# The second sweep's chain at new positions in five in-order queues of a graph-network kernel, with two gates in other PSUM banks, softmax row quantities made once, and part of the state and the row norm on GpSimd

## Chip, cores and metric

The kernel runs on one core of one Trainium2 chip. The metric is the device time of one execution in microseconds (us).

## What is computed

The input is `x` (8192 x 64) and a sparse adjacency matrix `adj` (8192 x 8192, float32, about one element in a thousand is not zero, all values are zero or positive, the diagonal is filled). Two layers follow each other, each added to its input and normalised by row:

```python
def L0(x, A):
    Ax = A @ x
    return 1.0 - 0.1 * x - 0.01 * jnp.sum(x * Ax, axis=1, keepdims=True)

def gru(x, h, w_ih, w_hh, b_ih, b_hh):
    ir, iz, inn = jnp.split(x @ w_ih.T + b_ih, 3, axis=1)
    hr, hz, hn = jnp.split(h @ w_hh.T + b_hh, 3, axis=1)
    r, z = sigmoid(ir + hr), sigmoid(iz + hz)
    n = jnp.tanh(inn + r * hn)
    return (1 - z) * n + z * h

def L1(h, adj):
    A = adj - diag(adj)
    support = concat([(A > 0) @ h, (A < 0) @ h], axis=1)
    edge = gru(support, h, *edge_weights)
    hw = h @ W_gat
    e_plus = leaky_relu(concat([(A > 0) @ hw, (A < 0) @ hw], axis=1) @ a, 0.2)
    att = softmax(where(A > 0, e_plus, -9e15 or e_minus), axis=1)
    node = gru((att * A) @ hw, h, *node_weights)
    return diag(adj)[:, None] * edge + diag(adj)[:, None] * node

x = layernorm(x + L0(x, adj))
x = layernorm(x + L1(x, adj))
```

The logit depends on the row alone, so a row's softmax has two values only: one for each of its `count` positive elements and one for its `N - count` zeros.

## The kernel before

The matrix is read in blocks of 512 rows (k = 0 to 15) by windows of 2048 columns. Such a unit is 4 MB in SBUF; three regions of a ring hold three units. A unit is four steps. In each step VectorE turns 2048 columns of the region in place in 32x32 squares (`turn`, L912), ScalarE makes a mask of signs of them and sums it (`scan`, L522), and TensorE multiplies, first the turned matrix (`products`), then the mask (`masked`).

There are two sweeps. The first, steps 0 to 255, makes A @ x for all rows and h = layernorm(x + L0) window by window, and whatever products with h it can have already. The second, steps 256 to 415, makes the products with h that are left, in the order k = 0, 12, 1, 13, 2, 14, 3, 15, 4, 8, 5, 9, 6, 10, 7, 11. After its products (L726, L743) each block of 512 rows has a chain of small work, the finals of layer 1, on all five engines:

- `lows` (ScalarE) copies halves of the sums out of PSUM; `add_saved` (GpSimd) adds what the first sweep had stored, for k >= 4; `add_sums` (VectorE) adds the rest.
- `logits` (TensorE), `softmax` (VectorE), `exps` (ScalarE), `probability` (VectorE), `widen` (GpSimd, L444), `spread` (TensorE, L818), `scale` (VectorE, L1031).
- `rows_of_h` (ScalarE), `turn_h` (TensorE, L761), `keep_turned_h` (ScalarE), `gate_of_h` (TensorE, L825).
- `gates_r_in` (TensorE, L834 to L838), `reset_gate` (ScalarE, tanh of r and `hn`), `reset` (VectorE), `gate_z` (TensorE, L843), `update_gate` (ScalarE, tanh of z, then of the candidate n, L607), `update` (VectorE, L1054 to L1057), `turn_back` (TensorE, L850).
- `row_norm` (VectorE), `row_root` (GpSimd, L453), `result` (VectorE), `store` (GpSimd, L458).

Each engine's program is one loop over steps n, and its queue is strictly in order: first the step's sweep work, then the chain operations whose block has its `chain` step c at n minus a fixed distance. c is 273, 283, ..., 423, one block every ten steps. So the place of an operation in a queue is written out by hand:

```python
        if block := plan.by_chain.get(n - 6):
            scale(block)
```

VectorE and the others may be at different n at the same time; only semaphores tie them. ScalarE's mask of step n waits for TensorE's `masked` of step n - 2 and for the turn of step n. A region is asked for anew by ScalarE two steps after its unit ends, and SyncE and ScalarE load two quarters of the unit each. The unit on the diagonal has its diagonal zeroed by GpSimd first (`drop_diagonal`, L416), at the step ahead of it.

The chain uses PSUM banks 4 to 7: GATE_R, GATE_IN, GATE_HN, STATE. Gate z follows gate r into bank GATE_R; the state turned back to rows follows the turned h in STATE. The tail is what is left of the loops after step 415, up to c + 15 of the last block. A second program on all engines runs only if a negative element was found; here it does not run.

Of the kernel before, what the change touches and what calls it, by code (L numbers as in the profile page):

```python
# [5 lines left out]
P = 128  # L6
# [6 lines left out]
NEG_INF = -9000000000000000.0  # L13
F_CONST, B_CONST, R_CONST = 1.0, 0.1, 0.01
# [21 lines left out]

MASKED, COUNTS, SMALL, TURN = 4, 5, 6, 7
GATE_R, GATE_IN, GATE_HN, STATE = 4, 5, 6, 7

# [34 lines left out]
class Plan:  # L74
# [3 lines left out]
    def __init__(self, N):  # L78
# [21 lines left out]
        self.tail = at + 16  # L100
# [26 lines left out]
def build_gnn(nc, x, adj, w_gat, a_gat, w_ih_e, w_hh_e, b_ih_e, b_hh_e, w_ih_n, w_hh_n, b_ih_n, b_hh_n, out):  # L127
# [27 lines left out]
    with stack:  # L155
# [34 lines left out]
        v["pcount"] = put("pcount", [P, NB], F32)  # L190
# [33 lines left out]
        for name in ("consts ident_made ones32_made two_made not_ident_made power_made pick_made "  # L224
# [7 lines left out]
                     "tanh_r h_part new_input tanh_z new_state state turned_back y_read y_added y_variance "  # L232
                     "y_rstd result stored soft_chain gru_chain y_chain misses missed flag_made asked").split():
# [115 lines left out]
def gpsimd_program(pool, v):  # L349
# [95 lines left out]

    def window_root(w):
        pool.wait_ge(v["s_variance"], w + 1)
        gp.tensor_tensor(out=v["lsum"][:, 3, :], in0=v["lsum"][:, 2, :], in1=v["power"][:, :],
                         op=ALU.pow).then_inc(v["s_rstd"], 1)

    def row_root(block):
        pool.wait_ge(v["s_y_variance"], block.i + 1)
        gp.tensor_tensor(out=v["ls"][:, 3, :], in0=v["ls"][:, 2, :], in1=v["power"][:, 0:4],  # L453
                         op=ALU.pow).then_inc(v["s_y_rstd"], 1)

    def store(block):
        pool.wait_ge(v["s_result"], block.i + 1)
# [4 lines left out]
    for n in range(plan.tail):  # L462
# [12 lines left out]
        block = plan.by_chain.get(n + 2)  # L475
        if block and block.k >= 4:
            load_saved(block)
        block = plan.by_chain.get(n)
        if block and block.k >= 4:
            add_saved(block)  # L480
        if block := plan.by_chain.get(n - 4):
            widen(block)
        if block := plan.by_chain.get(n - 13):
            row_root(block)
        if block := plan.by_chain.get(n - 14):
            store(block)
# [11 lines left out]
def scalar_program(act, v):  # L498
# [81 lines left out]
    def exps(block):  # L580
        act.wait_ge(v["s_logits"], block.i + 1)
        sc.activation(v["co"][:, 4, :, 0:2], v["co"][:, 3, :, 0:2], ACT.Exp).then_inc(v["s_exps"], 1)  # L582
# [7 lines left out]

    def reset_gate(block):
        act.wait_ge(v["s_gate_hn"], block.i + 1)
        act.wait_ge(v["s_gate_r"], block.i + 1)
        if block.i:
            act.wait_ge(v["s_state"], block.i)
            act.wait_ge(v["s_new_state"], block.i)
        sc.activation(v["tr"], wide_bank(v, GATE_R), ACT.Tanh, bias=v["brz"][:, 0:1],
                      scale=0.5).then_inc(v["s_tanh_r"], 1)
        sc.activation(v["hn"], wide_bank(v, GATE_HN), ACT.Identity, bias=v["bhn"][:, 0:1],
                      scale=0.5).then_inc(v["s_h_part"], 1)  # L600

    def update_gate(block):
        act.wait_ge(v["s_gate_z"], block.i + 1)
        sc.activation(v["tz"], wide_bank(v, GATE_R), ACT.Tanh, bias=v["brz"][:, 1:2],
                      scale=0.5).then_inc(v["s_tanh_z"], 1)
        act.wait_ge(v["s_new_input"], block.i + 1)
        sc.activation(v["nn"], v["hn"], ACT.Tanh, bias=v["bias"][:, 0, 2:3]).then_inc(v["s_new_state"], 1)  # L607

    for n in range(plan.tail):
# [14 lines left out]
        if block := plan.by_chain.get(n + 1):  # L624
            rows_of_h(block)
        if block := plan.by_chain.get(n):
            lows(block)
        if block := plan.by_chain.get(n - 3):
            exps(block)
        if block := plan.by_chain.get(n - 5):  # L630
            keep_turned_h(block)
        if block := plan.by_chain.get(n - 8):
            reset_gate(block)
        if block := plan.by_chain.get(n - 10):
            update_gate(block)
# [29 lines left out]
def tensor_program(pe, v):  # L665
# [175 lines left out]
    def gate_z(block):  # L841
        pe.wait_ge(v["s_tanh_r"], block.i + 1)
        mm(ps[LO, GATE_R, :], v["w_edge"][:, 1, :], v["sums"][:, :], start=True, stop=True, skip_group_check=True)  # L843
        mm(ps[HI, GATE_R, :], v["w_node"][:, 1, :], v["wsum"], start=True, stop=True,
# [774 lines left out]
```

## Time and profile before

| | |
|---|---|
| median of 3 runs | 1732.44 us (1725.27 to 1735.82) |
| the profiled execution | 1730.38 us |
| its span, first to last instruction | 1728.7 us |
| mean granted clock of TensorE | 0.959 |
| TensorE busy | 1532.3 us (89%) |
| VectorE busy | 1174.7 us (68%) |
| ScalarE busy | 1152.7 us (67%) |
| GpSimd busy | 119.4 us (7%) |
| DMA | 450.46 MB, mean 261 GB/s |

Shares are averages over stages that differ: the first sweep, the second sweep with its chains, and the tail. The profiled execution takes 1.7 us more than its span. A clock of 1.0 is TensorE's full speed.

### The profile page before, as it was taken

Reading aid. Unit: us, or ns where it says so; the run is one execution under the profiler, and the core shown is the slowest. Engines: PE = TensorE matmul, PEld = TensorE weight load, DVE = VectorE, ACT = ScalarE, POOL = GpSimd, SP = SyncE. Lnnn points to the kernel's source line nnn. Section 1 sums busy time; section 2 is a strip of 40 time slices with the busy share of each in tenths; the row PEclk is TensorE's granted clock in tenths of the full one; section 3 lists DMA queues with packets and bytes.
Section 4 is the critical chain, followed back from the end, with each engine's and each line's share of the span. In section 5 each row is a group of like instructions: output and inputs, shape, how many; then the busy total and the mean of one; then the engine's idle time right before and its main releaser. Section 6 shows DMA issues by size and latency. Waiting matters only on the chain.

```text
span 1728.7 us, 18818 instructions
## 1 busy us (share of the span) xinstructions
PE 1532.3 (89%) x7182; PEld 640.9 (37%) x7182; DVE 1174.7 (68%) x1039; ACT 1152.7 (67%) x1307; POOL 119.4 (7%) x157
## 2 busy tenths in 40 slices
PE   0888878999899999999999989888888888988874
PEld 0222223333344444444444434333333333433332
DVE  3577887777757656656447397777777777777753
ACT  0867658887678788788878757655565555556550
POOL 2000000000000000000000000101010111111110
PEclk9999999999999999999999999999999999899985
DMA  9999999999969889677777689776777677676600
GB/s 274 272 360 350 357 345 302 354 333 338 320 206 309 289 263 326 221 241 246 262 231 245 230 277 329 239 263 222 265 237 266 219 261 240 225 261 224 202 9 7
DMA packets 240271, 450.46 MB, mean 261 GB/s; under 512 B 24497, under 2 KB 24513, under 8 KB 240177
## 3 DMA queue, kind: packets, MB, share of 16 engines
q1 hardware_dynamic: 122256, 219.20, 39.4%
q10 hardware_dynamic: 114048, 219.17, 38.0%
q0 software_dynamic: 3872, 10.85, 2.0%
q8 instruction: 58, 0.95, 0.2%
q14 instruction: 37, 0.30, 0.1%
HBM read 443.94 MB, written 5.24 MB: 260 GB/s over the span
## 4 chain that ended last, share of the span: by engine, by line
PE 60%; DVE 16%; DMA 10%; issue 5%; ACT 5%; ACTq 3%; POOL 1%; DVEq 0%; SPq 0%
PE ps L715 20%; PE ps L726 10%; DMA ring<-in_adj 10%; PE ps L743 10%; PE ps L722 7%; DVE ring L912 7%; PE ps L754 3%; ACTq L303 2%; PE ps L761 2%; ACTq L294 1%; ACT mask L522 1%; PE ps L850 1%; PE ps L825 1%; ACT xn L568 1%; PE ps L799 1%
## 5 line engine op out<-in xcount | busy, mean ns | idle before, releaser
L912 DVE STREAM_TRANSPOSE ring<-ring 128x2048 f32<-128x2048 f32 x416 | 929.9, 2283 | 140.3 <-DMA ring<-in_adj 127.6
L522 ACT ACTIVATE mask<-ring 128x2048 fp32r<-128x2048 uint32 x256 | 489.2, 1911 | 244.9 <-DVE ring L912 185.6
L726 PE MATMUL ps<-ring,xh 128*64 128x512 f32 x1280 | 327.7, 635 | 71.6 <-DVE ring L912 71.6
L519 ACT ACTIVATE signs<-ring 128x2048 bf16<-128x2048 f32 x160 | 305.8, 1912 | 112.7 <-DVE ring L912 84.9
L722 PE MATMUL ps<-ring,xh 128*64 128x512 f32 x1280 | 324.2, 629 | 35.7 <-DVE ring L912 33.3
L715 PE MATMUL ps<-ring,xh 128*128 128x512 f32 x744 | 348.2, 610 | 0.0
L743 PE MATMUL ps<-mask,parts 128*128 128x512 f32 x1024 | 335.4, 449 | 0.4
L743 PEld LDWEIGHTS ps<-mask,parts 128*128 128x128 f32 x1024 | 180.8, 189 | 168.2 <-issue 138.4
L715 PEld LDWEIGHTS ps<-ring,xh 128*128 128x128 f32 x744 | 134.6, 191 | 163.8 <-issue 162.8
L528 ACT ACTIVATE junk<-ring 128x2048 bf16<-128x2048 f32 x96 | 182.0, 1896 | 0.0
L726 PEld LDWEIGHTS ps<-ring,xh 128*64 128x64 f32 x1280 | 80.3, 140 | 230.0 <-issue 142.0
L722 PEld LDWEIGHTS ps<-ring,xh 128*64 128x64 f32 x1280 | 80.0, 140 | 172.2 <-issue 121.2
L921 DVE TENSOR_TENSOR weighed<-ps,xT 64x512 f32<-64x512 f32 x32 | 21.9, 684 | 140.2 <-PE ps L715 139.7
L754 PE MATMUL ps<-signs,ones 128*32 128x512 bf16 x640 | 66.7, 398 | 3.2 <-ACT count L544 0.7
L582 ACT ACTIVATE co<-co 128x8 f32<-128x8 f32 x16 | 3.4, 211 | 89.1 <-DVE co L1012 89.1
L754 PEld LDWEIGHTS ps<-signs,ones 128*32 128x32 bf16 x640 | 17.7, 93 | 119.0 <-ACT signs L519 68.4
L378 POOL DMA_DIRECT2D xn<-in_x x16 | 12.2, 765 | 687.2 <-PE ps L761 687.2
L522 ACT ACTIVATION_READ_ACCUMULATOR mask<-ring 128x1 f32 x256 | 47.9, 187 | 0.0
L1054 DVE TENSOR_TENSOR xh<-ps,xh 128x512 f32<-128x512 f32 x16 | 11.1, 692 | 49.1 <-ACT xh L607 49.1
L761 PEld LDWEIGHTS ps<-ident,xn 128*64 128x64 f32 x512 | 34.7, 154 | 24.4 <-issue 24.4
L754 PE MATMUL ps<-mask,ones 128*32 128x512 bf16 x384 | 39.3, 399 | 0.0
L1031 DVE TENSOR_TENSOR xh<-ps,xh 64x512 f32<-64x512 f32 x16 | 11.1, 694 | 39.6 <-PE ps L818 39.6
(163 smaller groups left out, 939.5 us busy)
## 6 DMA issues: line engine op xcount, KB each, us to landing
ring<-in_adj SPq DMA_DIRECT2D x208, 1024.0 KB, 13.1
ring<-in_adj ACTq DMA_DIRECT2D x208, 1024.0 KB, 13.7
partial_sums<-sav POOLq DMA_DIRECT2D x12, 256.0 KB, 7.0
sav<-partial_sums POOLq DMA_DIRECT2D x12, 256.0 KB, 6.9
xn<-in_x POOLq DMA_DIRECT2D x16, 128.0 KB, 6.4
out<-yo POOLq DMA_DIRECT2D x16, 128.0 KB, 2.8
xh<-in_x SPq DMA_DIRECT2D x8, 128.0 KB, 18.8
xh<-in_x ACTq DMA_DIRECT2D x8, 128.0 KB, 19.9
```

The source lines that it names most:

```text
L303: eng.dma_start(v["xh"][Q * g:Q * g + Q, CPW * w:CPW * w + CPW, 0, :], v["x"][WIN * w + BANK * g:WIN * w + BANK * g + BANK, :].rearrange(" ...
L519: sc.activation(v["signs"][n % 2][:, :, :].rearrange(chunked, i=Q), at, ACT.Sign, accum_out=v["sign_sum"][:, column:column + 1]).then_inc( ...
L522: sc.activation(v["mask"][:, n % 2, :, :].rearrange(chunked, i=Q), at.bitcast(U32), ACT.Sign, accum_out=v["seen"][:, column:column + 1]).t ...
L528: sc.activation(v["junk"][:, :].rearrange("p (f c i) -> p f c i", f=RB, i=Q), at, ACT.Sign, accum_out=v["sign_sum"][:, column:column + 1]) ...
L715: last = mm(ps[:, bank, :], both[:, c, :], rhs, start=False, stop=end and i == CPS - 1, skip_group_check=True)
L722: last = mm(o, xh[:, c, 0, :], rhs, start=step.opens and i < 2, stop=end and i >= CPS - 2, skip_group_check=True)
L726: last = mm(o, xh[:, c, 1, :], rhs, start=step.opens and i < 2, stop=end and i >= CPS - 2, skip_group_check=True)
L743: last = mm(ps[:, bank, :], parts[:, c, :], v["mask"][:, n % 2, i, :], start=step.opens_masked and i == 0, stop=end and i == CPS - 1, skip ...
L754: last = mm(ps[Q * i:Q * i + Q, COUNTS, :], v["ones32"][:, :], marks, start=step.opens, stop=end, skip_group_check=True, tile_position=(0, ...
L761: last = mm(ps[half, bank, P * a:P * a + P], rows[:, a, :], ident[:], start=True, stop=True, skip_group_check=True)
L912: ve.transpose(square, square).then_inc(v["s_turned"], 1)
L921: ve.tensor_tensor(out=v["weighed"][half, :], in0=ps[half, o, :], in1=v["xT"][half, k % 2, :], op=ALU.mult).then_inc(v["s_weighed"], 1)
```

## The change

1. Every stage of the chain gets a new distance from c in its engine's queue, and some another order within one n. Distances before and after:

| engine | operation: before -> after |
|---|---|
| TensorE | logits 2 -> 3, turn_h 4, spread 5 -> 7, gate_of_h 6 -> 8, gates_r_in 7 -> 9, gate_z 9 -> 10, turn_back 12 -> 15 |
| VectorE | add_sums 1 -> 5, softmax 3 -> 7, probability 4 -> 9, scale 6 -> 11, reset 9 -> 14, update 11 -> state_part 16, row_norm 13 -> read_back 19, row_sum 21, square_sum 23 |
| ScalarE | lows 0 -> 1, rows_of_h -1 -> 2, exps 3 -> 6, keep_turned_h 5 -> 7, hn copied 8 -> 10, reset_gate 8 -> 11, update_gate 10 -> 12, candidate 10 -> 13 |
| GpSimd | load_saved -2 -> 2, add_saved 0 -> 5, widen 4 -> 10, update_share 15, new_state 17, add_rows 20, row_mean 22, row_root 13 -> 24, store 14 -> 24 |

2. Gate z goes to bank GATE_HN and the state turned back to bank GATE_R.
3. `prepare` makes N - count and a cap of the logit for all rows once, at step 267; the softmax has 8 small operations per block instead of 15.
4. The state's share, product and sum, and the row norm except for its two sums, are made by GpSimd.

The diff, cut to its core:

```diff
+GATE_Z, BACK = GATE_HN, GATE_R
-        self.tail = at + 16
+        self.tail = at + 25
# GpSimd
+    def update_share(block):
+        pool.wait_ge(v["s_tanh_z"], block.i + 1)
+        gp.tensor_scalar(v["tz"], v["tz"], 0.5, 0.5, ALU.mult, ALU.add).then_inc(v["s_z_made"], 1)
+    def new_state(block):
+        i = block.i
+        pool.wait_ge(v["s_state_part"], i + 1)
+        pool.wait_ge(v["s_z_made"], i + 1)
+        gp.tensor_tensor(out=v["tr"], in0=v["tr"], in1=v["tz"], op=ALU.mult).then_inc(v["s_state_chain"], 1)
+        pool.wait_ge(v["s_state_chain"], i + 1)
+        if i:
+            pool.wait_ge(v["s_turned_back"], i)
+        gp.tensor_tensor(out=v["state"][:, :].rearrange("p (c d) -> p c d", d=D), in0=v["tr"], in1=v["nn"],
+                         op=ALU.add).then_inc(v["s_state"], 1)
+    def add_rows(block):
+        i = block.i
+        pool.wait_ge(v["s_y_read"], i + 1)
+        pool.wait_ge(v["s_h_rows"], 4 * (i + 1))
+        gp.tensor_tensor(out=v["y"][:, :, :], in0=v["y"][:, :, :], in1=v["xn"][:, i % 2, :, :],
+                         op=ALU.add).then_inc(v["s_y_added"], 1)
+    def row_mean(block):
+        pool.wait_ge(v["s_y_sum"], i + 1)
+        chain.after(gp.tensor_scalar(ls[:, 1, :], ls[:, 0, :], 1.0 / D, None, ALU.mult))
+        chain.after(gp.tensor_tensor(out=y[:, :, :], in0=y[:, :, :], in1=ls[:, 1, :].unsqueeze(2).to_broadcast(rows),
+                                     op=ALU.subtract))
+        gp.tensor_tensor(out=v["ysq"][:, :, :], in0=y[:, :, :], in1=y[:, :, :], op=ALU.mult).then_inc(v["s_y_squared"], 1)
     def row_root(block):
...
+        pool.wait_ge(v["s_y_square_sum"], i + 1)
+        chain.after(gp.tensor_scalar(ls[:, 2, :], ls[:, 0, :], 1.0 / D, EPS, ALU.mult, ALU.add))
+        chain.after(gp.tensor_tensor(out=ls[:, 3, :], in0=ls[:, 2, :], in1=v["power"][:, 0:4], op=ALU.pow))
+        if i:
+            pool.wait_ge(v["s_stored"], 16 * i)
+        chain.after(gp.tensor_tensor(out=v["yo"][:, :, :], in0=y[:, :, :],
+                                     in1=ls[:, 3, :].unsqueeze(2).to_broadcast(rows), op=ALU.mult))
# ScalarE
     def exps(block):
-        act.wait_ge(v["s_logits"], block.i + 1)
+        act.wait_ge(v["s_logits"], 2 * (block.i + 1))
...
+    def keep_gate_of_h(block):
+        act.wait_ge(v["s_gate_hn"], block.i + 1)
+        if block.i:
+            act.wait_ge(v["s_new_state"], block.i)
+        sc.activation(v["hn"], wide_bank(v, GATE_HN), ACT.Identity, bias=v["bhn"][:, 0:1],
+                      scale=0.5).then_inc(v["s_h_part"], 1)
# TensorE
     def logits(block):
-            pe.wait_ge(v["s_h_part"], block.i)
+            pe.wait_ge(v["s_tanh_z"], block.i)
     def turn_h(block):
-            pe.wait_ge(v["s_y_read"], block.i)
+            pe.wait_ge(v["s_state_part"], block.i)
     def gates_r_in(block):
-            pe.wait_ge(v["s_tanh_z"], block.i)
+            pe.wait_ge(v["s_y_read"], block.i)
     def gate_z(block):
-        pe.wait_ge(v["s_tanh_r"], block.i + 1)
-        mm(ps[LO, GATE_R, :], v["w_edge"][:, 1, :], v["sums"][:, :], start=True, stop=True, skip_group_check=True)
+        pe.wait_ge(v["s_h_part"], block.i + 1)
+        mm(ps[LO, GATE_Z, :], v["w_edge"][:, 1, :], v["sums"][:, :], start=True, stop=True, skip_group_check=True)
# VectorE
+    def prepare():
+        dve.wait_ge(v["s_counts_read"], plan.K)
+        count = v["cz"][:, :, 0]
+        ve.tensor_scalar(v["cz"][:, :, 1], count, -1.0, float(v["N"]), ALU.mult, ALU.add).then_inc(v["s_prepared"], 1)
+        ve.tensor_scalar(v["cap"][:, :], count, 0.0, BIG, ALU.is_gt, ALU.mult).then_inc(v["s_prepared"], 1)
+        dve.wait_ge(v["s_prepared"], 2)
+        ve.tensor_scalar(v["cap"][:, :], v["cap"][:, :], 12.0 * NEG_INF, None, ALU.add).then_inc(v["s_prepared"], 1)
     def softmax(block):
+        ve.tensor_tensor(out=logit, in0=ps[:, GATE_HN, 0:4], in1=v["cap"][:, 4 * k:4 * k + 4],
+                         op=ALU.min).then_inc(v["s_logits_kept"], 1)
...
+        if i:
+            dve.wait_ge(v["s_exps"], i)
+        ve.scalar_tensor_tensor(out=co[:, 3, :, 0], in0=co[:, 0, :, 0], scalar=NEG_INF, in1=co[:, 0, :, 0],
+                                op0=ALU.max, op1=ALU.subtract).then_inc(v["s_logits"], 1)
+    def state_part(block):
+        dve.wait_ge(v["s_new_state"], i + 1)
+        dve.wait_ge(v["s_h_turned"], i + 1)
+        ve.tensor_tensor(out=v["tr"], in0=wide_bank(v, STATE), in1=v["nn"], op=ALU.subtract).then_inc(v["s_state_part"], 1)
+    def read_back(block):
+        dve.wait_ge(v["s_turned_back"], i + 1)
+        if i:
+            dve.wait_ge(v["s_y_chain"], YN * i)
...
+    def row_sum(block):
+        dve.wait_ge(v["s_y_added"], block.i + 1)
+        ve.tensor_reduce(v["ls"][:, 0, :], v["y"][:, :, :], AX, ALU.add).then_inc(v["s_y_sum"], 1)
+    def square_sum(block):
+        dve.wait_ge(v["s_y_squared"], block.i + 1)
+        ve.tensor_reduce(v["ls"][:, 0, :], v["ysq"][:, :, :], AX, ALU.add).then_inc(v["s_y_square_sum"], 1)
```

## Rows read from the trace of the kernel before

**Rows 1.** Stretches: length, busy us (x instructions) per engine, clock, DMA share, GB/s
```profile
600.00:1000.00 400.00, 399.86 (x1704) 182.91 (x1704) 228.72 (x130) 319.27 (x339) 9.86 (x11) 1.00 0.76 252
1042.00:1662.00 620.00, 552.88 (x2454) 239.40 (x2452) 471.41 (x582) 374.31 (x465) 66.97 (x76) 0.96 0.72 238
1662.00:1729.00 67.00, 31.35 (x128) 16.37 (x124) 25.63 (x79) 11.55 (x22) 8.01 (x10) 0.61 0.04 11
```

**Rows 2.** Waits, 1042 to 1662 us: total us, times, longest us
```profile
PEld ps L726 <- DVE ring L912: 80.7, 32, 4.9
...
DVE xh L1054 <- ACT xh L607: 45.3, 14, 3.3
```

**Rows 3.** Order of time, TensorE, 1100 to 1146 us: start, us, instructions, idle before
```profile
1101.71 1.94 PE L726 MATMUL ps<-ring,xh 128*64 128x512 f32 x8
...
1105.58 1.94 PE L726 MATMUL ps<-ring,xh 128*64 128x512 f32 x8
...
1109.62 1.94 PE L726 MATMUL ps<-ring,xh 128*64 128x512 f32 x8
...
1114.48 1.94 PE L726 MATMUL ps<-ring,xh 128*64 128x512 f32 x8
...
1117.47 1.94 PE L726 MATMUL ps<-ring,xh 128*64 128x512 f32 x8
...
1121.34 1.94 PE L726 MATMUL ps<-ring,xh 128*64 128x512 f32 x8
...
1124.33 1.94 PE L726 MATMUL ps<-ring,xh 128*64 128x512 f32 x8
...
1128.83 1.94 PE L726 MATMUL ps<-ring,xh 128*64 128x512 f32 x8 [1.43 <-DVE ring L912]
...
1133.69 1.94 PE L726 MATMUL ps<-ring,xh 128*64 128x512 f32 x8
...
1140.13 3.46 PE L726 MATMUL ps<-ring,xh 128*64 128x512 f32 x8 [3.37 <-DVE ring L912]
```

**Rows 4.** Order of time, TensorE, around the first block's h turn
```profile
1054.18 1.94 PE L726 MATMUL ps<-ring,xh 128*64 128x512 f32 x8 [0.18 <-DVE ring L912]
...
1058.04 1.94 PE L726 MATMUL ps<-ring,xh 128*64 128x512 f32 x8
```

**Rows 5.** Order of time, GpSimd, 1040 to 1660 us
```profile
1055.05 0.40 POOL L444 COPY prob<-co 128x256 f32<-128x256 f32 x1 [9.95 <-DVE co L1026]
...
1355.14 1.25 POOL L416 TENSOR_TENSOR ring<-ring,not_ident 128x512 f32<-128x512 f32 x1
...
1629.70 0.40 POOL L444 COPY prob<-co 128x256 f32<-128x256 f32 x1 [4.12 <-DVE co L1026]
```

**Rows 6.** DMA issues of SyncE, 1042 to 1662 us: KB, us to landing
```profile
ring<-in_adj SPq DMA_DIRECT2D x66, 1024.0 KB, 12.6
```

**Rows 7.** Groups, 1042 to 1662 us: busy us, mean ns, idle before
```profile
L522 ACT ACTIVATE mask<-ring 128x2048 fp32r<-128x2048 uint32 x142 | 271.6, 1912 | 163.8 <-DVE ring L912 151.1 <-PE ps L743 12.1
...
L437 POOL TENSOR_TENSOR lows<-lows,sav 128x512 f32<-128x512 f32 x11 | 13.9, 1268 | 245.9 <-ACT lows L578 245.9
...
L1057 DVE SCALAR_TENSOR_TENSOR state<-xh 128x512 f32<-128x512 f32 x14 | 9.7, 692 | 0.5
```

**Rows 8.** Order of time, VectorE, 1350 to 1360 us
```profile
1352.95 0.43 DVE L1079 TENSOR_TENSOR ysq<-y 128x256 f32<-128x256 f32 x1
...
1355.18 1.25 DVE L1010 TENSOR_SCALAR co<-co 128x4 f32<-128x4 f32 x1
1356.46 0.17 DVE L1011 TENSOR_TENSOR co<-co 128x4 f32<-128x4 f32 x1
...
1356.94 2.31 DVE L912 STREAM_TRANSPOSE ring<-ring 128x2048 f32<-128x2048 f32 x1
```

**Rows 9.** Order of time, all engines, in the tail
```profile
1664.91 1.17 PE L743 MATMUL ps<-mask,parts 128*128 128x512 f32 x4
...
1685.59 0.69 DVE L989 TENSOR_TENSOR xh<-ps,lows 64x512 f32<-64x512 f32 x1
```

More of the change, by code:

```diff
@@ L13 @@
 NEG_INF = -9000000000000000.0
+BIG = 3.0e38
 F_CONST, B_CONST, R_CONST = 1.0, 0.1, 0.01
@@ L231, in build_gnn @@
                      "probs h_turned h_kept spread scaled gate_hn gate_r gate_in gate_z "
-                     "tanh_r h_part new_input tanh_z new_state state turned_back y_read y_added y_variance "
-                     "y_rstd result stored soft_chain gru_chain y_chain misses missed flag_made asked").split():
+                     "tanh_r h_part reset_part new_input tanh_z z_made new_state state_part state turned_back y_read y_added y_sum y_squared y_square_sum "
+                     "stored prepared soft_chain state_chain y_chain misses missed flag_made asked").split():
             v["s_" + name] = sem(name)
@@ L849, in turn_back @@
         for a in range(4):
-            last = mm(ps[:, STATE, D * a:D * a + D], v["state"][:, P * a:P * a + P], v["two"][:, :],
+            last = mm(ps[:, BACK, D * a:D * a + D], v["state"][:, P * a:P * a + P], v["two"][:, :],
                       start=True, stop=True, skip_group_check=True)
@@ L868, in tensor_program @@
             outer_sums(block)
[L869 removed]
+        if block := plan.by_chain.get(n - 15):
+            turn_back(block)
+        if block := plan.by_chain.get(n - 10):
+            gate_z(block)
+        if block := plan.by_chain.get(n - 3):
             logits(block)
[L871 to L872 removed]
         if block := plan.by_chain.get(n - 4):
             turn_h(block)
[L875 removed]
+        if block := plan.by_chain.get(n - 7):
             spread(block)
[L877 removed]
+        if block := plan.by_chain.get(n - 8):
             gate_of_h(block)
[L879 removed]
+        if block := plan.by_chain.get(n - 9):
             gates_r_in(block)
[L881 to L883 removed]
+        if n == plan.chains[-1].chain + 11:
             missed()
@@ L1032, in scale @@
                          op=ALU.mult).then_inc(v["s_scaled"], 1)
-    GRU = 3
     def reset(block):
         i = block.i
-        chain = Chain(dve, v["s_gru_chain"], GRU * i)
         dve.wait_ge(v["s_tanh_r"], i + 1)
         dve.wait_ge(v["s_h_part"], i + 1)
+        ve.scalar_tensor_tensor(out=v["hn"], in0=v["tr"], scalar=1.0, in1=v["hn"], op0=ALU.add,
+                                op1=ALU.mult).then_inc(v["s_reset_part"], 1)
+        dve.wait_ge(v["s_reset_part"], i + 1)
         dve.wait_ge(v["s_gate_in"], i + 1)
-        chain.after(ve.scalar_tensor_tensor(out=v["hn"], in0=v["tr"], scalar=1.0, in1=v["hn"],
-                                            op0=ALU.add, op1=ALU.mult))
@@ L1141, in vector_program @@
             split_low(block.k // 4)
-        if block := plan.by_chain.get(n - 13):
-            row_norm(block)
+        if n == plan.first_steps + 11:
+            prepare()
         if block := plan.by_chain.get(n - 14):
-            result(block)
+            reset(block)
+        if block := plan.by_chain.get(n - 16):
+            state_part(block)
+        if block := plan.by_chain.get(n - 5):
+            add_sums(block)
+        if block := plan.by_chain.get(n - 7):
+            softmax(block)
+        if block := plan.by_chain.get(n - 9):
+            probability(block)
         if block := plan.by_chain.get(n - 11):
-            update(block)
-        if block := plan.by_chain.get(n - 9):
-            reset(block)
-        if block := plan.by_chain.get(n - 6):
             scale(block)
-        if block := plan.by_chain.get(n - 4):
-            probability(block)
-        if block := plan.by_chain.get(n - 3):
-            softmax(block)
-        if block := plan.by_chain.get(n - 1):
-            add_sums(block)
-        if n == plan.chains[-1].chain + 2:
+        if block := plan.by_chain.get(n - 19):
+            read_back(block)
+        if block := plan.by_chain.get(n - 21):
+            row_sum(block)
+        if block := plan.by_chain.get(n - 23):
+            square_sum(block)
+        if n == plan.chains[-1].chain + 8:
             compare()
-        if n == plan.chains[-1].chain + 5:
+        if n == plan.chains[-1].chain + 17:
             judge()
```

147 lines of the change are left out of this document (57 added, 90 removed).

## The prediction, made before the changed kernel was run

> **What bounds the kernel now.** I read the table of stretches first [rows 1]. In the middle of the first sweep (600 to 1000 us) TensorE is busy 399.86 of 400 us at full clock: nothing done to the chain of the second sweep can help there. From 1042 to 1662 us, the second sweep with its blocks' chains, TensorE is busy 552.88 of 620 us at a clock of 0.96, VectorE 471.41, ScalarE 374.31, GpSimd 66.97. After 1662 us follows a tail of 67 us in which no engine is busy half the time and the clock is 0.61. So two stretches can change, the 620 us and the 67 us.
>
> Next the waits of the 620 us [rows 2]. TensorE's loads wait 80.7 us for VectorE's transposes. VectorE in turn waits for chain work of others; the longest sum is 45.3 us for the candidate state's tanh. No wait of its transposes for a DMA is among the rows of this stretch. So VectorE is the late one, through its waits and not through being full: it is queued behind the chain, and while it stands there it transposes nothing.
>
> The size comes from TensorE's order of time [rows 3]. A step without chain work takes 1124.33 - 1121.34 = 2.99 us from one L726 to the next. The starts give what each chain operation adds: spread 3.87 - 2.99 = 0.88, gate of h 1.05, gates r and in 1.87, gate z 0.88, logits with turn back 1.87. The h turn adds 3.86 - 2.99 = 0.87 [rows 4]. Ten steps and one block's chain are therefore 29.9 + 7.4 = 37.3 us of TensorE. The real period is (1629.70 - 1055.05)/13 = 44.2 us, from the first and the last of fourteen probability copies [rows 5]. The missing 6.9 us are two stalls per block, 1.43 and 3.37 us at the head of L726, their weight loads ahead of them, and the slow clock after the long one: the eight matmuls behind it take 3.46 instead of 1.94 us [rows 3].
>
> **The change, part by part.**
>
> *Spreading.* Every stage moves, and not equally: logits, softmax, exp, probability, spread, scale, gates, reset stood at c+2, 3, 3, 4, 5, 6, 7, 9 on their engines and stand at c+3, 7, 6, 9, 7, 11, 9, 14. What VectorE takes from TensorE now comes four steps later in VectorE's order than the matmul in TensorE's (before: one step), while TensorE takes from VectorE at positions two steps behind. So nothing waits on the path as long as VectorE leads TensorE by two to four steps. Is such a lead to be had? Ten transposes at 2.3 us [rows 8] and a chain make VectorE's load 471.41/14 = 33.7 us per period [rows 1]; it is the faster one even now, and 29 us after the change (below), against 37.3. I laid one period out, TensorE's step c at 0, with the step and chain times just worked out, 2.3 us for a transpose, 2.1 for a mask (1.91 and the read of its sum, [rows 7]), 0.7 for a wide operation and 1.27 on GpSimd [rows 7]. Tightest is add_sums: `lows` ends at 4.5, the add on GpSimd at 5.8, reset at 6.5, the transpose at 8.8, the sums at 10.2; TensorE asks for them at 12.8. Candidate's tanh ends at 12.5, the state on GpSimd at 16, and turn_back asks at 21. Probability ends at 22.4 to 25, spread asks at 28. Scale ends at 29.6, gates ask at 35.8. ScalarE's mask for step c+3 is ready at 11.8, asked for at 13.8. The least slack is 2 us.
>
> *Loads.* A region is asked for two steps after its unit; a load takes 12.6 us to landing [rows 6] and a diagonal unit 1.25 us more on GpSimd [rows 5]. With some 2.3 us until the issue that is 16 us, or 4.3 of TensorE's steps at 3.73 us; the next unit begins 8 steps after the freed one ended. It lands 3.7 steps ahead of TensorE: enough for two, not by much. A block needs ten MB per 37.3 us, 281 GB/s; the stretch now moves 238 GB/s with the DMA engines busy 0.72 [rows 1], so 0.85 is asked.
>
> *VectorE's work.* Removed per block: two wide operations at 0.69 us [rows 7]; four on 128x256 at 0.43; two small ones of the row norm and seven of the softmax at 0.17 [rows 8]. The sum is 1.4 + 1.7 + 1.5 = 4.6 us, and 33.7 becomes 29 us. It is worth nothing by itself, being off TensorE's path; it makes the lead. The three small operations of `prepare` run once, 0.5 us, hidden.
>
> *GpSimd's work.* A wide two-input operation takes 1.27 us there against 0.69 [rows 7]. New are two of these, a wide one-input one that no row shows at that size (between 0.4, the copy of rows 5, and 1.27; I take 1.2, the size deciding), four on 128x256 (0.4 to 1.27, taken as 0.7, between half the wide one and its start-up) and two small ones. That is 7 us on top of 67/14 = 4.8, so 12 of 37 us. What is queued behind its new waits: `add_saved` behind the row root and the store's issue, the diagonal behind the state. VectorE waits for both, and gets them within its slack.
>
> *The common port.* In one place a row speaks against the change. At 1355.18 a VectorE operation on 128x4 takes 1.25 us and ends with GpSimd's diagonal of 1355.14 to 1356.39; its usual duration is 0.17 [rows 5, 8]. So GpSimd can hold VectorE up for as long as its own operation lasts. With GpSimd busy a third of the time, one or two of the ten or so VectorE operations per block that can be hit will be: about 1 us per block, inside a slack of 8 us. At the most all ten are hit: 11 us, and the period is 29 + 11 + waits = 41 us.
> The Trainium skill, page "SBUF — State Buffer", section "Who interferes with whom", says the two engines share one pair of ports, held for a whole instruction, and that VectorE competes with two SBUF inputs or in a two-port mode; by that rule too the transposes are free, and the row above agrees with it. By the rule at its worst the time is the 41 us rival's.
>
> *Banks and waits.* Gate z in the bank of HN and turn_back in that of R only exchange whom a matmul waits for: gate z for `h_part` instead of tanh r, gates r and in for `y_read` instead of tanh z. Both come steps ahead in the layout above. Cost nothing while the lead holds; if not, they are part of the slower rival.
>
> *Sum of the sweep.* TensorE becomes the bound. I take 38.0 us for the period: 37.3 and 0.7 for what slips. Between TensorE being fed without a break (37.3) and 39.5 with one short stall a block. Fourteen periods: 14 x (44.2 - 38.0) = 87 us off; bounds 97 and 66. The first sweep's evidence that TensorE can run without a gap once VectorE leads is its 399.86 of 400 us [rows 1].
>
> *Tail.* Before, the last block's sums start at 1685.59, 20.7 us after TensorE's last masked products at 1664.91 [rows 9], because they are queued behind the state of block 14. Now they stand behind its reset only: gone are two tanh and three wide operations at 0.7 and their handovers, 4 us. Softmax no longer stands behind a row norm, five operations at 0.43 and three at 0.17 with handovers, 3 us, twice; softmax and probability are six operations of 0.2 us shorter in sequence, twice, 2.4 us. Against it, in the last block: two GpSimd operations for two of VectorE, 1.1 us; four at 0.7 for 0.43, 1.1 us; handovers, about 0.6 us; and block 14 begins its sums a step later, 1.5 us. That is 12.4 - 4.3, so 8 us off; between 4, with half of the gains hidden behind TensorE's own slow matmuls, and 12, if GpSimd's part costs nothing more.
>
> Total: 1730.4 - 87 - 8 = 1635 us for the profiled execution; the median of the three runs stands 2 us above it, hence 1638 us.
>
> **The rivals.**
> 1. *Hit but not hidden* (the port, or lead lost once a block): period 41 us. 14 x 3.2 = 45 and 8 of the tail: 1680 us. For it: the 1.25 us row, the slack of only 2 us. Against: the 8 us that VectorE has left over.
> 2. *The change doesn't do what it says*: VectorE, ahead by four steps at each wait, stands there as long as now, and the stalls move. Period 44.2, only the tail gains: 1724 us. For it: waits of an in-order queue remain ten per block. Against: a stall of VectorE now costs TensorE only when the lead is used up.
> 3. *Slower: the lead is never built, because loads come late.* ScalarE asks for a region in its own order, and its exp now stands at c+6 behind a softmax at c+7. If it is held there, the request is late, VectorE has no data, ScalarE is held again. Place: the head of each unit, 2.5 per block. Price: today's stall of 3.4 us with 1.5 us of slow clock, 5 us each: 37.3 + 12.5 = 49.8, so 14 x 5.6 = 78 on top, less 8: 1802 us. It decides from the point where request to landing, 16 us now, exceeds the six steps of 3.73 us that leave a lead of two, 22 us. Against it: 6 us of margin, and no wait for a load in this stretch.
>
> **How the numbers follow.** The forecast (37.3 to 39.5) has a chance of 0.72, rival 1 0.17, rival 2 0.06, rival 3 0.05. The likeliest alone: 14 x 6.9 + 12 = 109 off gives 1623, 66 + 4 off gives 1662. Up to rival 1's 1680 and two for its own spread, the range is 1620 to 1682; outside lie rivals 2 and 3 and the edge of the first. About 1% is what a measurement here can tell from no change: faster 0.89, within 1% 0.06 (rival 2, at -0.4%), slower 0.05.
>
> **What the new profile would show.** Right: L726's successor waits for VectorE less than 1 us per block (80.7 us of load waits falls below 20); a period of 37.3 to 39.5 us between probability copies; clock near 1.00 in the second sweep; VectorE busy about 29 us a period; its waits for TensorE still there and harmless; the tail some 8 us shorter. Wrong: loads ended by a transpose, transposes ended by a DMA (rival 3), VectorE's small operations at 1.2 us in number (rival 1), or ScalarE's masks last. The forecast falls if any of the 2 us slacks is in truth negative, for that recurs in all fourteen blocks.

## The result, and the profile after

| | before | changed |
|---|---|---|
| median of 4 runs | 1732.13 us | 1629.76 us (1628.44 to 1632.95) |
| ratio | | 0.9411, 95% interval 0.9386 to 0.9437 |
| span of the profiled execution | 1728.7 us | 1626.7 us |
| second sweep, from the start of the first L726 (now L793) to that of the last masked matmul | 982.5 to 1665.7: 683.2 us | 977.6 to 1570.8: 593.2 us |
| from there to the end | 63.0 us | 55.9 us |

The span is 102.0 us shorter: 90.0 in the second sweep, 7.1 in the tail, and 4.9 in the first sweep, whose program is the same. Among the fourteen profiled kernels of this study it takes 976 to 987 us, whatever is in the second one, so those 4.9 us are not the change's.

The stretches of the changed kernel (length, busy us with instructions of TensorE, its loads, VectorE, ScalarE, GpSimd; clock; DMA share; GB/s), to be read against [rows 1]:

```profile
600.00:1000.00 400.00, 397.92 (x1708) 181.71 (x1708) 230.20 (x132) 317.40 (x337) 9.85 (x11) 1.00 0.77 252
1042.00:1567.00 525.00, 522.54 (x2425) 228.18 (x2424) 400.30 (x373) 366.43 (x458) 148.75 (x192) 1.00 0.84 278
1567.00:1627.00 60.00, 29.49 (x136) 16.29 (x134) 18.99 (x47) 14.07 (x28) 27.61 (x37) 0.67 0.05 12
```

TensorE is busy 522.54 of 525 us and at full clock: the second sweep now looks like the middle of the first. VectorE still idles a quarter of the time. GpSimd has gone from 11% to 28%.

The waits that answer to [rows 2], 1060 to 1560 us:

```profile
DVE xh L1112 <- ACT xh L656: 50.8, 13, 6.0
...
DVE ring L979 <- POOL ring L421: 25.2, 9, 3.7
...
PEld ps L810 <- ACT mask L575: 21.2, 27, 0.8
...
DVE ring L979 <- DMA ring<-in_adj: 16.5, 9, 3.3
...
PEld ps L866 <- DVE sums L1058: 4.3, 4, 1.6
PEld ps L793 <- DVE ring L979: 3.3, 9, 0.4
```

VectorE's waits have not gone; the longest sum is 50.8 us where it was 45.3. Even its transposes now wait for loads and for the diagonal. What has gone is TensorE's wait behind them: of 80.7 us of load waits (65.0 of them in the stretch 1060 to 1560) 3.3 are left. The only wait of TensorE for VectorE's chain work that is left in the sweep is the logits' for `add_sums`, the place that the layout by hand had called tightest. The largest sum of its load waits for another engine is now for ScalarE's mask, 21.2 us in 27 places of at most 0.8 us; there the layout had its least slack, 2 us. TensorE is busy all the same.

The period, between the first and the fourteenth probability copy (to [rows 5]), is (1546.68 - 1060.21)/13 = 37.4 us against a worked-out floor of 37.3:

```profile
1060.21 0.39 POOL L449 COPY prob<-co 128x256 f32<-128x256 f32 x1 [21.94 <-DVE co L1100]
...
1546.68 0.40 POOL L449 COPY prob<-co 128x256 f32<-128x256 f32 x1 [6.27 <-DVE co L1100]
```

Groups of the same stretch (busy us, mean ns of one), to [rows 7]:

```profile
L459 POOL TENSOR_TENSOR xh<-xh 128x512 f32<-128x512 f32 x13 | 16.8, 1290 | 59.9 <-DVE xh L1122 59.9
...
L1112 DVE SCALAR_TENSOR_TENSOR xh<-xh 128x512 f32<-128x512 f32 x13 | 12.8, 985 | 50.8 <-ACT xh L656 50.8
...
L477 POOL TENSOR_TENSOR y<-y,xn 128x256 f32<-128x256 f32 x13 | 9.4, 727 | 0.0
...
L453 POOL TENSOR_SCALAR xh<-xh 128x512 f32<-128x512 f32 x13 | 8.0, 617 | 20.1 <-ACT xh L663 19.8
...
L1082 DVE SCALAR_TENSOR_TENSOR co<-en 128x4 f32<-128x4 f32 x13 | 5.6, 433 | 0.4
```

The two-input operation on 128x512 costs GpSimd 1.29 us as expected, the one-input one 0.62, the ones on 128x256 0.73 and 0.61. Two operations of VectorE have become longer: `reset` (L1112) 0.99 us on average where it was 0.69, and the softmax's L1082 0.43 where the same took 0.18. The order of time shows why:

```profile
1151.38 1.27 POOL L442 TENSOR_TENSOR lows<-lows,sav 128x512 f32<-128x512 f32 x1 [3.99 <-ACT lows L631]
...
1151.96 1.23 DVE L1112 SCALAR_TENSOR_TENSOR xh<-xh 128x512 f32<-128x512 f32 x1 [5.89 <-ACT xh L656]
```

```profile
1087.19 1.28 POOL L463 TENSOR_TENSOR state<-xh 128x512 f32<-128x512 f32 x1
...
1088.03 0.46 DVE L1082 SCALAR_TENSOR_TENSOR co<-en 128x4 f32<-128x4 f32 x1
```

L1112 takes 1.23 to 1.56 us where it starts within `add_saved` (L442) or the diagonal (L421), and 0.69 in the other blocks. Among those are two in which the diagonal had less than 0.1 us left, and two in which `add_saved` started after L1112: at 1338.85 L1112 keeps its 0.69, and L442, started at 1339.18, takes 1.50. L1082 ends with `new_state` (L463), at 1088.5. It is the hold-up of [rows 5, 8], some 0.5 us a block. In L1112's case it comes from the distances and not from the moved work: both GpSimd operations are old ones, they only meet `reset` at its new place.

The tail, to [rows 9] (order of time):

```profile
1583.11 0.84 POOL L504 DMA_DIRECT2D out<-yo  x1 [0.56 <-POOL yo L499]
1583.97 1.27 POOL L442 TENSOR_TENSOR lows<-lows,sav 128x512 f32<-128x512 f32 x1
...
1585.34 0.69 DVE L1056 TENSOR_TENSOR xh<-ps,lows 64x512 f32<-64x512 f32 x1 [3.66 <-POOL lows L442]
...
1586.80 1.78 PEld L866 LDWEIGHTS ps<-va,sums 64*128 64x128 f32 x8 [7.08 <-DVE sums L1058]
```

The last block's sums wait 3.66 us for GpSimd, and TensorE 7.08 us for them, because the addition of the stored sums (L442) stands in GpSimd's queue behind the root, result and store (L504) of block 13 of 0 to 15: c+24 of that block is step 427, c+5 of the last one 428. That wait was not in the prediction's sum.

### The profile page after: what moved, and what is told of

The parts are those of the page before. It is cut to its first block, busy times and chain, and to the rows that moved or that the text cites. A ratio compares the mean times of both kernels' runs of the same rounds, so it can differ in the third digit from the quotient of the medians.

```text
span 1626.7 us, 18816 instructions
## 1 busy us (share of the span) xinstructions
PE 1499.4 (92%) x7182; PEld 630.2 (39%) x7182; DVE 1103.4 (68%) x802; ACT 1149.4 (71%) x1307; POOL 222.1 (14%) x301
## 4 chain that ended last, share of the span: by engine, by line
PE 71%; DMA 13%; DVE 5%; ACTq 3%; issue 3%; POOL 2%; ACT 1%; POOLq 0%; SPq 0%; DVEq 0%
PE ps L782 21%; PE ps L793 16%; PE ps L810 15%; DMA ring<-in_adj 13%; PE ps L789 7%; DVE ring L979 4%; PE ps L821 3%; ACTq L308 2%; PE ps L828 1%; ACTq L299 1%; PE ps L917 1%; PE ps L892 1%; PE ps L866 1%; PE ps L904 1%; PE ps L885 1%
## 5 line engine op out<-in xcount | busy, mean ns | idle before, releaser
L789 PE MATMUL ps<-ring,xh 128*64 128x512 f32 x1280 | 320.7, 623 | 32.6 <-DVE ring L979 30.1
L793 PE MATMUL ps<-ring,xh 128*64 128x512 f32 x1280 | 311.6, 608 | 6.1 <-DVE ring L979 4.5
L793 PEld LDWEIGHTS ps<-ring,xh 128*64 128x64 f32 x1280 | 78.0, 136 | 156.5 <-issue 145.9
L1112 DVE SCALAR_TENSOR_TENSOR xh<-xh 128x512 f32<-128x512 f32 x16 | 15.4, 964 | 62.8 <-ACT xh L656 62.8
L421 POOL TENSOR_TENSOR ring<-ring,not_ident 128x512 f32<-128x512 f32 x16 | 20.5, 1280 | 177.3 <-DMA ring<-in_adj 177.3
L828 PEld LDWEIGHTS ps<-ident,xn 128*64 128x64 f32 x512 | 30.8, 140 | 17.8 <-issue 17.8
L828 PE MATMUL ps<-ident,xn 128*64 128x128 f32 x512 | 34.4, 278 | 0.0
```

The source lines that it names most:

```text
L789: last = mm(o, xh[:, c, 0, :], rhs, start=step.opens and i < 2, stop=end and i >= CPS - 2, skip_group_check=True)
L793: last = mm(o, xh[:, c, 1, :], rhs, start=step.opens and i < 2, stop=end and i >= CPS - 2, skip_group_check=True)
L828: last = mm(ps[half, bank, P * a:P * a + P], rows[:, a, :], ident[:], start=True, stop=True, skip_group_check=True)
```

## The experiments

Medians and ratios are against the kernel before on the same chip. "Sweep" is the second sweep as in the table above and "tail" the rest, both from each kernel's profile. The kernel before had 1731.5 us beside spread_only, relief_only, lead_less3 and saved_first, 1729.5 beside banks_only, softmax_only, gpsimd_only and lead_less2, and 1731.1 beside the other four.

| kernel | distances | softmax | state, row norm | median us | ratio (95%) | sweep | tail |
|---|---|---|---|---|---|---|---|
| before | old | 15 ops | VectorE | 1732.1 | 1 | 683.2 | 63.0 |
| banks_only | old | 15 | VectorE | 1729.2 | 0.9998 (0.9981 to 1.0015) | 681.7 | 63.2 |
| softmax_only | old | 8 | VectorE | 1690.8 | 0.9775 (0.9743 to 0.9807) | 641.6 | 60.8 |
| gpsimd_only | old | 15 | GpSimd | 1654.4 | 0.9574 (0.9547 to 0.9601) | 615.6 | 58.2 |
| relief_only | old | 8 | GpSimd | 1634.3 | 0.9444 (0.9425 to 0.9463) | 595.1 | 54.8 |
| spread_only | new | 15 | VectorE, root ahead of widen | 1666.0 | 0.9627 (0.9611 to 0.9643) | 614.5 | 62.4 |
| spread_alone | new | 15 | VectorE, root behind widen | 1632.8 | 0.9429 (0.9399 to 0.9459) | 595.9 | 54.7 |
| spread_softmax | new | 8 | VectorE, root behind widen | 1627.2 | 0.9397 (0.9373 to 0.9421) | 590.5 | 52.1 |
| the change | new | 8 | GpSimd | 1629.8 | 0.9411 (0.9386 to 0.9437) | 593.2 | 55.9 |

**Distances and banks alone (spread_only).** The softmax, `update` and `row_norm` of the kernel before at the new places:

```diff
-        if block := plan.by_chain.get(n - 16):
-            state_part(block)         # one operation, the rest on GpSimd
+            state_part(block)         # all three operations of update
-        (n - 19) read_back, (n - 21) row_sum, (n - 23) square_sum
+        (n - 19) row_norm, (n - 20) result      # GpSimd: (n - 19) row_root, (n - 20) store
```

> The new distances and banks alone: softmax with its 15 small operations, state and row norm on VectorE as before. Theory L (the distances give VectorE a lead, the moved work is worth little in the sweep): VectorE's load is 34 us a block again, still under TensorE's 37.3, so the period stays 37.3 to 38.5 us and the time is 1625 to 1645 us. Theory R (VectorE's relief of 4.6 us a block is what freed TensorE): the period is 41 us or more, the time over 1675 us.

Measured 1666.0 us: between the two expectations. The waits of 1060 to 1560 us and the order of time around a spread (L870) show whom TensorE waits for:

```profile
PEld ps L870 <- POOL prob L449: 25.9, 12, 2.6
```

```profile
1301.80 1.03 POOL L492 TENSOR_TENSOR ls<-ls,power 128x4 f32<-128x4 f32 x1 [31.14 <-DVE ls L1132]
...
1302.80 0.39 POOL L449 COPY prob<-co 128x256 f32<-128x256 f32 x1
1303.24 0.85 PEld L870 LDWEIGHTS ps<-ident,prob 128*64 128x64 f32 x8 [1.77 <-POOL prob L449]
```

The probability copy L449 starts when the root L492 ends; its input had been ready for long. In my edit the root stood at c+9 in GpSimd's queue and `widen` at c+10, so each block's spread waited for the last block's row norm. That is a fault of the experiment's own placing, and it took a run of its own.

**The same without that fault (spread_alone).**

```diff
-        (n - 19) row_norm, (n - 20) result      # GpSimd: (n - 19) row_root, (n - 20) store
+        (n - 19) read_back, (n - 20) row_norm, (n - 21) result
+        # GpSimd: (n - 10) widen ahead of (n - 20) row_root, then (n - 21) store
```

> As spread_only (distances and banks, all work on VectorE as before), but with the row norm split: read_back at 19, the rest at 20, its root on GpSimd behind widen in the queue and not ahead of it. In spread_only TensorE waited 25.9 us of load waits at spread for the probability copy, which stood behind the root. If that queue place was the loss: 1640 to 1655 us, 25 us or more below spread_only's 1666. If VectorE's load of 34 us against 37.3 is itself too much: within 8 us of 1666.

1632.8 us, better than the 1640 to 1655 expected. The medians are 33 us apart, the profiled executions 25 us. The wait for the probability copy, 25.9 us in the sweep of spread_only, is gone. The edit also splits VectorE's row norm and puts most of it one step later, and the two were not tried apart. The stretch from 1060 to 1560 us:

```profile
1060.00:1560.00 500.00, 499.18 (x2335) 219.64 (x2336) 444.01 (x561) 351.34 (x440) 64.01 (x71) 1.00 0.85 283
```

VectorE is busy 444 of 500 us and TensorE 499: with the new distances VectorE may be 89% full and TensorE still has no gap.

**GpSimd's part taken out (spread_softmax).** The changed kernel with state and row norm on VectorE, split as above.

> The changed kernel without its GpSimd part (state and row norm on VectorE, split as in spread_alone): distances, banks and the softmax with 8 operations. If a lead and relief are substitutes for each other, the 32 us a block that VectorE then has are covered: 1625 to 1638 us, no GpSimd part needed. If each us of VectorE's work still counts with the new distances: 1640 to 1660 us.

1627.2 us against the changed kernel's 1629.8: no difference that these runs can tell. Once the chain is spread, the move to GpSimd brings nothing.

**The lighter work at the old distances (relief_only).** The changed kernel with the distances of before; the row norm's pieces at 13, 14 and 15:

```diff
-    DVE: reset 14, state_part 16, add_sums 5, softmax 7, probability 9, scale 11, read_back 19, row_sum 21, square_sum 23
+    DVE: square_sum 15, row_sum 14, read_back 13, state_part 11, reset 9, scale 6, probability 4, softmax 3, add_sums 1
     (the other engines likewise at their old distances)
```

> The old distances with the lighter softmax, the new banks and GpSimd's part of state and row norm (the row norm's pieces at 13, 14 and 15). Theory L: VectorE still asks one step after TensorE and stands there; of 4.6 us a block some is gained, since VectorE's queue was the late one, but GpSimd's operations stand in the same line: period 41 to 44 us, 1685 to 1730 us. Theory R: period under 39 us, under 1655 us.

1634.3 us: neither end of theory L's range, but theory R's. Nearly the whole gain is there without any spreading. The stretch from 1060 to 1560 us, and its waits:

```profile
1060.00:1560.00 500.00, 496.45 (x2302) 216.63 (x2304) 391.25 (x357) 350.31 (x438) 144.75 (x189) 1.00 0.85 283
```

```profile
DVE xh L1122 <- ACT xh L670: 42.4, 13, 3.3
...
PEld ps L793 <- DVE ring L979: 18.3, 39, 1.3
```

VectorE is as light as in the changed kernel (391 of 500 us), still waits for the candidate's tanh (42.4 us), and TensorE's load waits for it are 18.3 us in 39 places, 1.3 us the longest, at a clock of 1.00.

**Which part of it.** Three kernels at the old distances: nothing but the banks and their waits; that and the lighter softmax; that and GpSimd's part.

```diff
 # banks_only, against before
+GATE_Z, BACK = GATE_HN, GATE_R
 # softmax_only: + prepare(), softmax with 4 and probability with 4 operations
 # gpsimd_only:  + update_share, new_state, add_rows, row_mean, row_root on GpSimd
```

> The kernel before with nothing but the new banks of gate z and turn_back and the waits that go with them. Theory Q (VectorE's queue was the path, its work of 33.7 us a block and its waits of 10.5 making the 44.2; what is taken out of its work shortens the period): nothing is taken out, 1720 to 1735 us. Theory B (the exchanged waits are what helped the run that has the relief at old distances): under 1690 us.

> The banks_only kernel and the softmax with 8 small operations instead of 15. Theory Q: 7 x 0.2 = 1.4 us a block less in VectorE's queue, 14 to 15 blocks, and 2 to 3 us in the tail: 20 to 26 us below banks_only, 1695 to 1712 us. Rival theory N (only a lead counts, small operations are noise): within 6 us of banks_only.

> The banks_only kernel with GpSimd's part of the state and of the row norm, and the old softmax. Theory Q: 2 x 0.72 and about 2.0 us a block out of VectorE's queue, 3.4 us, so 48 us in the sweep, and up to 1.5 us a block more if the slow clock after the long stall goes too: 1655 to 1685 us. Theory N: GpSimd takes 1.27 us for what VectorE does in 0.69 and VectorE waits for the end: 1720 us or more.

The banks alone do nothing (0.9998). The softmax gives 38 us, more than the 20 to 26 expected of it; GpSimd's part gives 75, its 1654.4 us just under the range of 1655 to 1685. In the sweep these are 40.1 us for seven operations of 0.2 us in fourteen to fifteen blocks (20 us of work), and 66.1 us for 3.4 us a block (50 us of work). So each us taken out of VectorE's queue brings more than one. Part of the difference is the clock, which softmax_only's profile has at 0.972 and gpsimd_only's at 0.976 where banks_only has 0.958: the long stall is gone with which the clock fell. In softmax_only's stretch the longest wait is 2.6 us where it was 4.9:

```profile
PEld ps L779 <- DVE ring L965: 57.4, 37, 2.6
```

How the rest divides is not settled. Five of the seven operations also stood between the logits and ScalarE's exp, behind which its next mask is queued: its wait for them is 42.7 us where banks_only has 57.5. And GpSimd's part also spreads the row norm, one lump of VectorE's at step 13 before, over steps 13, 14 and 15.

**How much lead (lead_less3, lead_less2).** All distances of VectorE's chain operations smaller by three, or by two:

```diff
-DVE: 14 reset, 16 state_part, 5 add_sums, 7 softmax, 9 probability, 11 scale, 19 read_back, 21 row_sum, 23 square_sum
+DVE: 11,       13,            2,          4,         6,             8,        16,           18,         20     (less3)
+DVE: 12,       14,            3,          5,         7,             9,        17,           19,         21     (less2)
```

> The changed kernel with every chain operation of VectorE three steps earlier (2, 4, 6, 8, 11, 13, 16, 18, 20), so that it asks for TensorE's results one step behind them, as before the change; work and banks stay. Theory L: VectorE can't lead by more than one step at these waits, transposes come late again, load waits of L793's successor return at 40 us or more in all, time 1670 to 1725 us. Theory R: VectorE has the same light load, time within 10 us of the changed kernel's 1630 us.

> The changed kernel with VectorE's chain operations two steps earlier instead of three (the run with three took 1725 us). There VectorE asked at the same step for what ScalarE makes (reset at 11 behind reset_gate at 11, state_part at 13 behind candidate at 13), so it could not be ahead of ScalarE's mask at all; with two it is one step ahead, as in the order of before. If a lead over ScalarE of one step is what decides: 1630 to 1650 us. If the distance to TensorE decides gradually: 1665 to 1700 us.

With three less, 1724.9 us (0.9960, 0.9943 to 0.9978); with two less, 1626.9 us (0.9416, 0.9389 to 0.9443), below both ranges expected. All or nothing, with the same light work in both. The waits of the first:

```profile
ACT mask L575 <- DVE ring L979: 176.3, 84, 4.2
...
PEld ps L793 <- DVE ring L979: 62.4, 37, 5.2
...
DVE xh L1112 <- ACT xh L656: 56.4, 11, 6.6
...
DVE xh L1122 <- ACT xh L670: 34.5, 11, 3.3
DVE co L1096 <- ACT co L635: 31.9, 12, 3.8
```

and of the second:

```profile
DVE xh L1112 <- ACT xh L656: 52.3, 13, 6.0
...
ACT mask L575 <- DVE ring L979: 34.0, 35, 2.9
...
PEld ps L793 <- DVE ring L979: 4.4, 12, 0.4
DVE co L1096 <- ACT co L635: 3.2, 6, 0.6
```

VectorE waits as long for the gates' activation (L1112) in both, 56.4 and 52.3 us. With three less it asks in three places at the same step at which ScalarE makes: for the exps at c+6 (L1096), the gates at c+11 (L1112) and the candidate at c+13 (L1122). The first and the last are the waits that grew: 31.9 us where two less has 3.2, and 34.5 where it has none. In each place ScalarE makes the thing behind its own mask of that step: when VectorE gets it, ScalarE has nothing to mask (its masks wait 176.3 us for transposes, 34.0 with two less), and TensorE soon nothing to multiply (62.4 us of load waits, up to 5.2). One step of distance more, and 4.4 us are left. Which of the three places does it is not shown, as all three moved together.

**Later loads (late_loads).** Regions of the second sweep are asked for four steps after the unit's end:

```diff
-        unit = plan.by_unit_end.get(n - 2)
+        unit = plan.by_unit_end.get(n - 4)      # for units of the second sweep
```

> The changed kernel with each region of the second sweep asked for four steps after its unit's end and not two, some 7.5 us later. By the slower rival's threshold (16 us from free to landing, 22 us allowed) 23.5 us is past it: transposes end waits for DMA in number, TensorE stalls at most units, 36 of them by 1.5 us and more with the slow clock after: 1660 to 1720 us. If the margin was larger than worked out: under 1640 us.

1729.5 us (0.9977, 0.9952 to 1.0003): the whole gain is lost; the time is 9.5 us above the upper end of the range expected. The waits and the stretch from 1060 to 1560 us:

```profile
DVE ring L983 <- DMA ring<-in_adj: 88.2, 17, 11.4
DVE ring L983 <- POOL ring L421: 62.7, 11, 10.0
```

```profile
1060.00:1560.00 500.00, 450.63 (x1976) 196.24 (x1978) 326.54 (x311) 294.10 (x370) 117.04 (x153) 0.94 0.74 246
```

VectorE waits 88.2 us for loads and 62.7 for the diagonal behind them; the clock is 0.94. So late data alone takes the lead away, as the slower rival had it. By the prediction's estimate of 16 us from request to data, the point where it begins lies between 16 and 16 + 2 x 3.73 = 23.5. What the rival names as the start, ScalarE held at its exp and asking late for that reason, was not tried.

**GpSimd's queue place (saved_first)**, with the stored sums added at c+3 instead of c+5:

```diff
-        block = plan.by_chain.get(n - 2)     # load_saved
+        block = plan.by_chain.get(n)
-        block = plan.by_chain.get(n - 5)     # add_saved
+        block = plan.by_chain.get(n - 3)
```

> The changed kernel with the load of the stored sums at c and their addition on GpSimd at c+3 in place of c+2 and c+5, so ahead of the row root and the store of an earlier block. If the queue of GpSimd is what delays the sums (11.4 us of TensorE's load waits at the logits in the sweep, 7.1 us in the tail): 4 us less in the tail and some of the 11 us in the sweep, 1618 to 1626 us. If those waits are covered otherwise: 1629 us, unchanged.

1634.1 us (0.9450, 0.9426 to 0.9474). In its profile the tail is 53.8 us (55.9) and the sweep 590.6 (593.2), so 2.1 us off the tail where 4 were expected, and the median is no better than the changed kernel's: its profiled first sweep took 6.5 us longer, and differences of this size between runs hide it. Not shown in time.

**A version for the tail (last_on_vector)**: lead_less2 and saved_first together, and `if block.i == plan.K - 1` the state and the row norm on VectorE.

> A version meant to beat both: VectorE two steps earlier as in lead_less2 (1626.9 us), the stored sums added ahead of the row root as in saved_first, and state and row norm of the last block alone on VectorE, since in the tail they are on the path. Off the tail: 2 us for the queue place, 1.1 us for the state, 1.5 to 2 us for the row norm. 1619 to 1625 us. If these hand-overs are hidden: 1627 us.

1626.9 us (0.9389, 0.9367 to 0.9411), not the 1619 to 1625 aimed at. The tail is 50.2 us, the shortest here, 5.7 below the changed kernel's; lead_less2 alone has 53.9 and saved_first alone 53.8, so about 1.6 us of it are left for the last block's work on VectorE. The ratio is 0.2% better than the changed kernel's and the intervals overlap. It is as fast as lead_less2 and spread_softmax; that it beats the change is not shown.

## Why the prediction was right, and where a step of it was not

- *The number*: by the profiled executions 1628.4 us against 1635, 7 us better. The second sweep gave 90.0 us for 87 forecast, the tail 7.1 for 8, and the first sweep 4.9 that the change has no part in. So of these 7 us the 4.9 are luck.
- *The bound after the change*: right. TensorE without a gap, period 37.4 us against a floor of 37.3 from adding up starts in [rows 3, 4]; VectorE's work is 400.30/14 = 28.6 us a period, forecast 29. The 0.7 us a period that were to slip did not. Fourteen times the 6.8 us by which the period fell would be 95 us, though, and the sweep gave 90.0: the sum takes all of the sweep as such periods, and the thirteen that the rows span make 88.1.
- *The spreading makes a lead, and a lead is enough*: right, shown by spread_alone (1632.8 us with VectorE 89% busy), lead_less2 and lead_less3. The layout by hand named its own weakest places: the logits for `add_sums`, where alone TensorE's chain work still waits for VectorE in the sweep, and ScalarE's mask, for which its loads wait 21.2 us.
- *VectorE's work "is worth nothing by itself, being off TensorE's path; it makes the lead"*: this step failed. The lead is there without it (spread_alone), and by itself, at the old distances, it is worth 97 us (relief_only). The step before it, that VectorE was late "through its waits and not through being full", was half of the truth. This queue was full with work and waits together: 33.7 us of work, and the other 10.5 of the 44.2 almost all waits (the four largest sums of them for other engines make 9.5 us a block). Shorten either, and the period falls until TensorE's 37.3 stops it. The change does both, and each alone would have done: 97 and 98 us make 102 together, not 195. The forecast didn't suffer, since the floor is the same from both sides.
- *Rival 1, the common port*: the mechanism is there and sized about right (0.5 us a block measured, 1 us taken), hidden under VectorE's slack. That it is the moved work that does it was half right: L1082 is held by `new_state`, but L1112 by old operations, and spread_softmax, with GpSimd's part taken out, has `reset` at 1.00 us just as well:

```profile
L1098 DVE SCALAR_TENSOR_TENSOR xh<-xh 128x512 f32<-128x512 f32 x13 | 13.0, 1000 | 49.8 <-ACT xh L642 49.8
```

  The Trainium skill, "SBUF — State Buffer", section "Who interferes with whom", has that a VectorE instruction with two SBUF inputs contends with a GpSimd one that reads SBUF. The trace agrees: L1112, which has two, goes from 0.69 to 1.23 us and more beside L442 and L421, and the transposes, with one, stay at 2.3. That an operation has one input doesn't spare it by itself, as L1010 of [rows 8] has one and was held to 1.25 us.
- *Rival 2*: a wait that stays is harmless while there is a lead. Right: 50.8 us of them remain.
- *Rival 3*: did not happen, though its sign showed: transposes wait for loads nine times, 16.5 us, where the prediction had found none, and VectorE's lead covers them. late_loads shows that later data costs the whole gain, 1729.5 us; the rival's 1802 was not reached. Its figure of 22 us allowed was not tested closer than 16 to 23.5.
- *GpSimd's work*: 12 us a block forecast, 148.75/14 = 10.6 measured. The one-input wide operation was set at 1.2 us, "the size deciding", and took 0.62, where a two-input one of the same size takes 1.29: the number of inputs counts as well.
- *Tail*: 8 us forecast, 7.1 measured, by luck in part: GpSimd's queue took some back, 3.66 us in which the last sums wait behind an older block's root and store. The prediction named that place ("`add_saved` behind the row root and the store's issue") and took it as covered; it is covered in the sweep and not in the tail. Without it the tail is 2.1 us shorter (saved_first); with the two steps less of lead_less2 and the last block's state and row norm on VectorE as well, 5.7 (last_on_vector).
- *Banks*: cost and bring nothing, as said (banks_only 0.9998).

## What to carry to other kernels

An in-order queue is late by its work plus its waits. Compare that sum with the next engine's floor before choosing a cure; lighter work and greater distance between asking and making both shorten it, and where each alone reaches the floor, as here, their gains don't add. Work out the floor by adding up starts, lay one period out, and look for pairs in which the engine that has to lead asks at the same step at which the engine behind it makes: three such pairs together cost the whole gain here. The other way round it did not: in relief_only ScalarE asks for the softmax at the step at which VectorE makes it, c+3, and the gain is there. When work is moved to an idle engine, look at what stands behind it in its queue, above all in the tail, where no step's work covers it.

## What was not expected of the hardware

- The fall from 1626.9 to 1724.9 us by one step of distance, and from 1629.8 to 1729.5 by asking for loads two steps later. A lost lead costs more than its stall, since TensorE comes back slower from the long ones: behind the 3.37 us of [rows 3] eight matmuls take 3.46 us instead of 1.94. The clock over 1060 to 1560 us is 1.00 in the changed kernel and lead_less2, 0.95 in lead_less3 and 0.94 in late_loads.
- A one-input operation on 128x512 takes GpSimd 0.62 us, less than half of the 1.29 of a two-input one, and about VectorE's 0.69 for a two-input one.
- Not every GpSimd operation holds VectorE up. In the kernel before, two-input operations of the softmax start within the root of the row norm (L453) in block after block, and keep their 0.17 us:

```profile
1354.12 1.04 POOL L453 TENSOR_TENSOR ls<-ls,power 128x4 f32<-128x4 f32 x1 [12.99 <-DVE ls L1081]
...
1354.57 0.17 DVE L1007 TENSOR_TENSOR co<-co 128x4 f32<-128x4 f32 x1
```

  In the changed kernel at 1580.26 us L1112 runs wholly beside that root (L496) and takes its 0.69; there it is the root that is longer, 1.61 us instead of 1.04.
